# Multilevel attention: the turned context and the output product moved ahead in TensorE's and ScalarE's order

## What was changed

In the order of TensorE the context of tile t-1 is turned right after T1 of tile t, and the output product stands between the near scores and the pooled scores of tile t+1. ScalarE's copy of the turned context comes after its copy of T1 instead of T3. VectorE's order is as it was.

```diff
-                def scores(t, at):
+                def near_scores(t, at):
 
                     if not (isinstance(t, int) and t == 0):
                         pe.wait_ge(s_sub, t * 5 - 1)
...
+
+                def far_scores(t, at):
                     if not (isinstance(t, int) and t == 0):
                         pe.wait_ge(s_sub, t * 5)
                     pe.wait_ge(s_kx, t + 1)
...
                         turn(b, j, 0)
                         turn(b, j, 1)
+                        if not first(b, j):
+                            turn_context(t - 1)
                         extras(b, "E", j, after2[1], t + 3)
...
-                        scores(t + 1, after[1])
+                        near_scores(t + 1, after[1])
+                        if not first(b, j):
+                            out_project(t - 1)
+                        far_scores(t + 1, after[1])
                         turn(b, j, 2)
                         turn(b, j, 3)
-                        if not first(b, j):
-                            turn_context(t - 1)
                         turn(b, j, 4)
-                        if not first(b, j):
-                            out_project(t - 1)
...
                         keep_turned(b, j, 0)
                         keep_turned(b, j, 1)
+                        if not first(b, j):
+                            keep_context(t - 1)
                         keep_turned(b, j, 2)
                         keep_turned(b, j, 3)
-                        if not first(b, j):
-                            keep_context(t - 1)
                         keep_turned(b, j, 4)
```

More of the change, by code:

```diff
@@ L1507, in _ @@
                 cleaned(None, "E", 0)
-                scores(0, 0)
+                near_scores(0, 0)
+                far_scores(0, 0)
                 sequences(pe, seq)
```

## The program it belongs to

```python
qkv = x @ W_attn + b_attn
q, k, v = jnp.split(qkv, 3, axis=2)
...
As = [S[:, :, qg, kg].reshape(bh, n, m)]          # near scores
for l in range(1, L + 1):                         # pooled (far) scores
    Al = jnp.einsum('bcwd,bcpd->bcwp', q.reshape(bh, nbl, w, d), Kprev)
    As.append(Al.reshape(bh, n, p))
maxes = jnp.stack([A.max(axis=-1) for A in As], axis=-1)
mn = maxes.min(axis=-1, keepdims=True)
exps = [jnp.exp(A - mn) for A in As]
...
out = near weights @ near values + pooled weights @ pooled values, over their sum
return o @ W_proj + b_proj
```

## The kernel as it stood

| | before |
|---|---|
| median of 3 executions | 7527.09 us |
| lowest, highest | 7513.84, 7544.21 us |
| profiled execution: time, span | 7524.32 us, 7522.5 us |
| granted TensorE clock, mean of the span | 0.916 |
| this stage's loop of tiles | about 2290 to 2847 us |
| TensorE, VectorE, ScalarE busy there | 449.0, 277.8, 245.7 us |

### Its profile

One profiled execution on the slowest core, in us unless ns is written; L12 is line 12 of the kernel. 1 busy time (PEld: TensorE's weight loads), 2 busy tenths in 40 slices (PEclk: granted clock), 3 DMA queues, 4 the chain that ended last, 5 costly groups with the idle time before them and its releaser, 6 DMA issues. The chain is left out here.

```text
span 7522.5 us, 223906 instructions
## 1 busy us (share of the span) xinstructions
PE 6083.1 (81%) x85514; PEld 4069.2 (54%) x85514; DVE 4899.4 (65%) x8518; ACT 3517.6 (47%) x5724; POOL 3068.4 (41%) x1935
## 2 busy tenths in 40 slices
PE   7999999645987786678868886887788778878885
PEld 4666666424765554445545554555456445545653
DVE  4888886354124544568747875786688668757774
ACT  4888886312334442245434543554354445534452
POOL 0000000000000001378737873785577468837772
PEclk8999998767998986889989998999999999999998
DMA  4000000000000000032222222222222222222222
GB/s 136 19 18 19 17 19 23 5 0 23 0 4 6 2 2 5 10 81 67 66 57 65 67 64 59 64 68 67 55 68 64 65 57 69 66 56 67 65 64 56
DMA packets 383168, 335.62 MB, mean 45 GB/s; under 512 B 175527, under 2 KB 270026, under 8 KB 381642
## 3 DMA queue, kind: packets, MB, share of 16 engines
q1 hardware_dynamic: 382794, 330.40, 17.5%
HBM read 79.26 MB, written 50.34 MB: 17 GB/s over the span
## 5 line engine op out<-in xcount | busy, mean ns | idle before, releaser
L2358 PE MATMUL loc_p_w<-layer_wqkv,loc_sT 128*128 128x512 f32 x2304 | 1212.5, 636 | 13.0 <-DVE loc_part L2485 12.5
L2682 POOL TENSOR_TENSOR loc_rnorm<-loc_floor,minus_half 128x16 f32<-128x16 f32 x384 | 1117.4, 2910 | 213.3 <-DVE loc_floor L2498 189.8
L2674 POOL TENSOR_TENSOR loc_rot<-loc_rot,loc_part 128x512 f32<-128x512 f32 x768 | 975.9, 1282 | 486.8 <-DVE loc_part L2485 486.6
L2483 DVE TENSOR_TENSOR loc_rot<-loc_p_w,layer_table 128x512 f32<-128x512 f32 x768 | 526.6, 686 | 669.2 <-ACT loc_square L2587 630.9
L496 DVE CUSTOM_DVE_ANT_0 att_biased<-att_p_s,time_bias 128x1024 f32<-128x1024 f32 x512 | 625.4, 1222 | 176.1 <-PE att_p_s L428 99.3
L546 ACT ACTIVATE att_probs<-att_biased,att_least 128x1024 f32<-128x1024 f32 x512 | 590.6, 1153 | 177.9 <-DVE att_least L496 168.7
L2587 ACT ACTIVATE loc_square<-loc_p_w 128x512 f32<-128x512 f32 x768 | 460.1, 599 | 448.7 <-PE loc_p_w L2358 448.7
L437 PE MATMUL att_p_t<-ident,att_probs 128*128 128x128 f32 x4096 | 564.7, 275 | 26.9 <-DVE att_pT L504 14.9
L437 PEld LDWEIGHTS att_p_t<-ident,att_probs 128*128 128x128 f32 x4096 | 468.8, 141 | 168.7 <-issue 59.3
L2358 PEld LDWEIGHTS loc_p_w<-layer_wqkv,loc_sT 128*128 128x128 f32 x2304 | 378.7, 198 | 277.8 <-ACT loc_v L2595 121.5
L2485 DVE TENSOR_TENSOR loc_part<-loc_p_w,layer_table 128x512 f32<-128x512 f32 x768 | 521.7, 679 | 0.0
(11 more groups left out here) (412 smaller groups left out, 12199.3 us busy)
## 6 DMA issues: line engine op xcount, KB each, us to landing
loc_vw<-loc_v SPq DMA_DIRECT2D x3060, 64.0 KB, 2.0
loc_slot<-mirror SPq DMA_DIRECT2D x384, 32.0 KB, 1.7
mirror<-x_tok SPq DMA_DIRECT2D x192, 64.0 KB
gff_slot<-mirror SPq DMA_DIRECT2D x96, 128.0 KB, 2.5
mirror<-x_tok SPq DMA_DIRECT2D x48, 256.0 KB, 2.3
layer_wqkv<-in_L_ffn_Wqkv SPq DMA_DIRECT2D x7, 1536.0 KB, 8.0
q_terms<-prj_parts SPq DMA_DIRECT2D x24, 384.0 KB, 3.2
att_q<-q_terms SPq DMA_DIRECT2D x64, 144.0 KB
```

Of the source, the lines that this page charges most:

```text
L2358: pe.matmul(p_w[n % 2][:], sT[:, s, :], wqkv[:, m * CH:(m + 1) * CH], start=True, stop=True).then_inc(s_w, 1)
L2483: dve.tensor_tensor(rot[:, m], x, cos.to_broadcast([P, HH, LOCAL_DH]), ALU.mult)
L2674: pool.tensor_tensor(rot[:, m], rot[:, m], part[:, m], ALU.add).then_inc(s_add, 1)
L2682: pool.tensor_tensor(rnorm[:, half], floor_[:, half], g.minus_half[:, 0:LOCAL_HEADS], ALU.pow).then_inc(s_pow, 1)
```

## Measured

New time over old: 0.9924, so faster.

| | before | after |
|---|---|---|
| median, 6 executions each | 7522.07 us | 7470.01 us |
| lowest, highest | 7508.93, 7544.21 us | 7453.40, 7474.40 us |
| profiled execution: time, span | 7524.32 us, 7522.5 us | 7474.30 us, 7472.5 us |
| the 32 tiles, from the trace | 559.4 us | 511.6 us |
| TensorE's mean granted clock in them | 0.89 | 0.98 |

The ratio is 0.9924, with a 95% interval from 0.9908 to 0.9941: faster by 0.76%, some 57 us; the two medians differ by 52.1 us. Of the 50.0 us between the two profiled spans, 47.8 us are in the 32 tiles. The edit acts there and nowhere else.

A forecast was written before the change was run, and what follows sets the result against it. TensorE was taken as busiest, with each tile ending in a chain of output product, VectorE's residual add and next mixing product. Gains of 11, 6 and 12 us summed to 29 us: 7498 us, range 7467 to 7524.

The forecast's parts named there:

- The exponentials start earlier in the tiles without projections: Tiles without projections, two in eight: ScalarE's exponentials stop waiting for VectorE's centring, 1.4 us in 8 tiles, 11 us gained.
- Nothing is gained from earlier centring in projecting tiles: Tiles with projections: ScalarE is held by its copies of the projections, so VectorE's earlier centring buys nothing.
- The end of the tile gains 0.2 us: Tile end: next mixing product could start 0.65 us sooner, less 0.49 us of output product; about 6 us over 32 tiles.
- The turned context moves at no cost: TensorE's order: the turned context moves from one hole of TensorE to another, at no cost.
- could at worst wait for VectorE's context in the 24 projecting tiles: Turned context ahead of the scores waits 1 us in each of 24 tiles: near 7534 us; chance of slower 0.04.
- The clock: Tiles without projections: a shorter wait keeps TensorE at 2.4 GHz in a third of them, 12 us; in all, over 30.

## Looking back

### Why the prediction was wrong in size

The prediction said 7498 us, 29 us faster, most likely within 0.5%, with a range of 7467 to 7524 us, because VectorE's centring of the scores would start earlier. The time fell by 0.76%, about 57 us by the ratio and 52 us by the medians: the direction was right and 7470.01 us lies at the fast end of the range, but the gain was about twice the forecast. The edited stage of the attention works in 32 tiles, eight for each of four sequences; tiles 3 and 4 of a sequence carry no projections. The 32 tiles took 559.4 us before and 511.6 us after. The grant below is the share of TensorE's full clock: 1.00 is 2.4 GHz, 0.50 is 1.2 GHz. Point by point:

- **The exponentials start earlier in the tiles without projections** (1.4 us in 8 tiles, 11 us). This held. In a tile 4, ScalarE now begins them right after its copy of the values instead of 1.50 us later, and TensorE's wait for them, ahead of turning the weights, fell from 2.31 to 0.69 us. With the clock left out, such a tile can be put at about 14.8 us before: it took 16.44 us with the grant at 0.90, and in a projecting tile that same grant cost 17.86 - 16.23 = 1.6 us. It takes 13.3 us after. One of the eight had a wait of only 1.1 us before and took 13.70 us, so this makes about 11 us in all.
- **Nothing is gained from earlier centring in projecting tiles.** This held: at a grant of 1.00 such a tile took 16.29 us before and 16.43 us after, and with the new order in all tiles but 2 and 3 of a sequence, so that the centring of tiles 3 and 4 stayed late, the kernel was no faster (ratio 1.0000).
- **The end of the tile gains 0.2 us** (6 us in all). This missed, by little. The output product between the scores takes 0.83 us, not the 0.5 us that the term allowed, and the mixing's weight load now waits for ScalarE's last copy of turned weights (24.9 us in 26 tiles) where the mixing waited 0.6 us a tile for the residual add. At a grant of 1.00 the projecting tiles are longer than in the old order by up to 0.6 us, some 4 us in all.
- **The turned context moves at no cost, and could at worst wait for VectorE's context in the 24 projecting tiles.** The first held: with the turned context and its copy moved alone, the tiles took 558.4 us against 559.4 us. The second did not come: the profile after has one such wait, of 1.0 us.
- **The clock** (12 us, with over 30 us named as possible). This is the step that failed. Its mechanism was right. But the term let only a third of the tiles without projections keep 2.4 GHz, without a reason for a third, and it had nothing for the tiles with projections. Before, seven of the eight tiles without projections lost the clock, with grants from 0.59 to 0.90; after, all eight ran at 1.00. Of the 24 others, 12 fell below 1.00 before and 5 after. The mean grant over the 32 tiles rose from 0.89 to 0.98. Of the 47.8 us that the tiles gained, some 7 us are schedule (11 us less the 4 us of the projecting tiles), and about 40 us are clock, by this subtraction: some 25 us in the eight tiles and 15 us in the others, the second less certain. For all eight tiles the prediction named over 30 us; they gave 25 us, as the loss before was not 4 us in each but on average 3 us.

The main cause of the measured outcome is therefore the shorter wait of TensorE for the exponentials in tiles 3 and 4, mostly through the clock that follows it. With this wait alone put back, in 8 of the 32 tiles, TensorE idled 15 us more. The eight tiles went from 106.5 us to 143.1 us, where the kernel before needs 142.7 us, and the program lost 42 us (7511.92 against 7470.01 us). The whole stage lost 46.8 us in the profiled execution, but 6.8 us of these lie in two tiles that run before the first wait put back, and so are not its doing. The opposite test agrees: with the wait left where it was and filled with 12 useless products a tile, the same eight tiles ran at 1.00 and took 122.4 us instead of 142.7 us.

What stays open is what exactly tips the clock, and why the projecting tiles lose or keep it. With fewer useless products (6 in tiles 3 and 4, 3 in every projecting tile) four of the eight tiles lost the clock again, two of them with no wait left for the exponentials. In the kernel after, the projecting tiles lost it only in the opening tile and around the jump back of the loop that does three of the four sequences. With the new order in tiles 2 and 3 alone, the 24 other tiles were 16 us slower than before; with it everywhere else, the stage was 5.7 us slower; with both, it was 47.8 us faster. Each of these is one profiled execution, and the opening tile alone, which no edit touches, differed by 2.6 us between profiles, so part of the first two may be chance. A brief loss (a grant of 0.90) makes a tile 1.6 us longer and so shifts every wait behind it, and where the next one falls may decide whether the clock goes again. That was argued from the traces and not tested. Both kernels with useless products were also 57 us faster behind the tiles (4615 against 4672 us), in code that was not edited. There the grant was 0.50 for some 600 us instead of 701 us, and half of these 100 us is 50 us; why the clock held better there is open.

The Trainium skill, TensorE: Matmul & The Clock Gate, section "HAM oscillation — how this bites in real kernels", tells of a kernel in which a wait in every round throttled TensorE again, so that each next piece started slow. The trace agrees in kind: tiles 3 and 4 waited 2.3 us, and the scores behind the wait ran at 1.2 GHz. The same section reckons the loss at half of the throttled time, which as an estimate would give 52 us here for the 103 us that went away; the subtraction above gives about 40 us. TensorE's busy time in the tiles fell by 46.2 us (450.90 to 404.72 us), so part of the slow time held no work.

### What to carry to other kernels

Where TensorE is the busiest engine, price a wait by the clock as well as by its length: here some 15 us of idle time cost about 40 us. To see it, ask the profile for the granted clock tile by tile instead of for the whole stage, and compare tiles at 1.00 with tiles at 1.00 before anything is put down to a new order. Look too at the tiles that run ahead of the first edited one: what changes there is not the edit's doing. If a wait cannot be taken away, filling it with useless products is a quick test of whether the clock is what it costs. Here 12 products a tile kept the clock and 6 did not always.

### What the runs showed of the hardware that was not expected

- TensorE lost its clock after waits of 2.3 us. In the tile 3 that began at 2481.31 us in the kernel before, the windows show it busy 1.62 us of the 4 us from 2482 us, still at 1.00, and the grant falling in the next 4 us:

```profile
2482.00:2486.00 4.00, 1.62 (x13) 1.27 (x12) 3.84 (x10) 2.34 (x4) 0.82 (x3) 1.00 0.01 2
2486.00:2490.00 4.00, 2.80 (x10) 1.41 (x8) 1.74 (x6) 1.69 (x4) 0.00 (x0) 0.59 0.00 0
```

- Adding 12 products, 2.94 us together, to a wait of 2.3 us shortened eight tiles by 20 us together.
- The clock differs between profiles in places where the kernels' code is the same: the opening tile of the stage took 18.4 to 18.5 us in four profiles and 20.9 to 21.0 us in four others.
- A loop with some more TensorE instructions in it showed stalls of 1.7 us in its mixing at a grant of 1.00. The unedited program behind it took 57 us less, with the grant at 0.50 for some 100 us less. The reason for either is not known.
